# Second attention in units of 14 steps: mask inside VectorE's maxima, low halves and weighing on GpSimd, shared banks, rows in the scores' ring

### What is the reference?

```python
x = _layernorm(x + _L0_attn_ref(x, ...))
# second attention
q, k, v = heads(x @ Wq + bq), heads(x @ Wk + bk), heads(x @ Wv + bv)
att = einsum('bhqd,bhkd->bhqk', q, k) * scale
att = where(causal, att, -inf)
y = einsum('bhqk,bhkd->bhqd', softmax(att), v)
qc = heads(x @ Wcq + bcq)
kc, vc = heads(ctx @ Wck + bck), heads(ctx @ Wcv + bcv)
attc = einsum('bhqd,bhkd->bhqk', qc, kc) * scale
y = y + einsum('bhqk,bhkd->bhqd', softmax(attc), vc)
x = _layernorm(x + y.reshape(...) @ Wp + bp)
x = _layernorm(experts(x))
```

### What was edited?

A unit has 14 steps in place of 16. The causal mask, formerly added by TensorE, is now a term of VectorE's operation that takes the maxima of causal blocks; each such operation comes with a small memset. The two shortest causal blocks (128 and 256 keys) of both pairs of heads share a bank, in the pass of maxima and in the scores, where one exponential then covers two heads. Projections are copied out of bank a by ScalarE in full precision, and GpSimd makes high and low halves from the copy. ScalarE also copies the turned result out of bank a; VectorE inverts the sums of both parts at once and GpSimd weighs. The rows of maxima go through the ring of the scores in place of bank a, and ScalarE sends them in place of GpSimd. GpSimd's additions of a bias are spread over the clock. The steps of what follows are moved up with the shorter clock (the first upward matmuls of the experts from step 299 to 265).

```diff
         UNITS = GROUPS * B
-        SLOT = 16
-        CLOCK = range(SLOT - 9, SLOT * (UNITS + 4) + 1)
-        CROSS, SELF, MAX, ROWS_AT, SCORE, VALUE, COPY, TURN, ADD = -13, -9, 16, 33, 38, 42, (49, 57), (61, 63), 64
-        FILL = 12
+        SLOT = 14
+        CLOCK = range(SLOT - 9, SLOT * (UNITS + 4) + 8)
+        CROSS, SELF, MAX, ROWS_AT, SCORE, COPY, TURN, ADD = -21, -3, 16, 32, 36, (45, 53), (47, 57), 58
+        VALUE = {4: 0, 6: 1, 7: 2, 8: 3, 10: 4, 12: 5, 14: 6, 16: 7}
+        KEEP = {1: 0, 3: 1, 4: 2, 5: 3}
+        SPLIT_SELF, SPLIT_CROSS = SELF + 3, CROSS + 3
+        FILL = 7
+        BIASED = (FILL + 7, FILL + 14, FILL + 21)
...
-        def max_group(i):
-
-            return i % 2, NT - 1 - i // 4 if i % 2 == 0 else i // 4, i // 2 % 2
+        def blocks(self_blocks):
+
+            return [(0, b, pairs) for b in self_blocks for pairs in (((0,), (1,)) if b in self_blocks[:2] else ((0, 1),))], [
+                (1, b, (pair,)) for b in range(NT) for pair in range(2)]
+
+        own_max, cross_max = blocks(range(NT - 1, -1, -1))
+        MAXIMA = [g for pair in zip(own_max, cross_max) for g in pair] + cross_max[len(own_max):]
+        own_score, cross_score = blocks(range(NT))
+        SCORES = own_score + cross_score
+        assert len(MAXIMA) == len(SCORES) == SLOT
+        MAXIMA_BEFORE = [2 * sum(len(pairs) for _, _, pairs in MAXIMA[:i]) for i in range(SLOT + 1)]
+        PART = S // 2
+
+        def max_bank(u, i, h):
+
+            use = 2 * (SLOT * u + i) + h
+            v, last = divmod((use - 3) // 2, SLOT)
+            pairs = len(MAXIMA[last][2])
+            return bank_m[use % 3], MAXIMA_BEFORE[SLOT] * v + MAXIMA_BEFORE[last] + ((use - 3) % 2 + 1) * pairs if use > 2 else 0
...
-        emptied = {"turn": sm["dve_y"], "cross": sm["dve_cross"], "self": sm["dve_self"], "rows": sm["act_rows"],
+        emptied = {"turn": sm["act_t"], "cross": sm["act_cross"], "self": sm["act_self"],
                    "turn y": ps["act_y"], "product": ps["dve_w"], "turn x": ps["dve_lo"]}
 
         def bank_a_free(pe, name, i):
 
             if (name, i) in before:
                 other, j = before[name, i]
-                pe.wait_ge(emptied[other], j + 1)
+                pe.wait_ge(emptied[other], j + 1 - {"self": 1, "cross": 2}.get(other, 0))
...
             def maximum(u, i):
-                x, qb, pair = max_group(i)
-                keys, mm = (qb + 1) * P if x == 0 else S, [None, None]
+                x, qb, pairs = MAXIMA[i]
+                keys = (qb + 1) * P if x == 0 else S
                 if i == 0:
                     pe.wait_ge(sm["moved"], MOVES * DMA * (u + 1))
                 if i == 0 and u == 0:
                     pe.wait_ge(sm["cst"], 3 * DMA)
-                for h in range(2):
-                    j, o = 32 * u + 2 * i + h, h * FAR
-                    if j > 2:
-                        pe.wait_ge(sm["dve_b"], j - 2)
-                    mm[h] = pe.matmul(bank_m[j % 3][:, 0:keys], q[u % 3][o:o + ROW_M, pair, x, qb * P:(qb + 1) * P],
-                                      k[u % 3][o:o + ROW_M, pair, x, 0:keys], start=True, stop=x == 1)
-                if x == 0:
-                    for n in range(2):
-                        for h in range(2):
-                            j, o = 32 * u + 2 * i + h, h * FAR
-                            mm[h] = pe.matmul(bank_m[j % 3][:, qb * P:(qb + 1) * P], identm[o:o + FAR, n, :],
-                                              tri_q[o:o + FAR, n, :], start=False, stop=n == 1)
-                for h in range(2):
-                    mm[h].then_inc(sm["pe_b"], 1)
+                for n, pair in enumerate(pairs):
+                    for h in range(2):
+                        o, (to, free) = h * FAR, max_bank(u, i, h)
+                        if n == 0 and free > 0:
+                            pe.wait_ge(sm["dve_b"], free)
+                        pe.matmul(to[:, n * PART:n * PART + keys], q[u % 3][o:o + ROW_M, pair, x, qb * P:(qb + 1) * P],
+                                  k[u % 3][o:o + ROW_M, pair, x, 0:keys], start=True, stop=True).then_inc(sm["pe_b"], 1)
 
             def rows(u):
+                use = score_use["rows", u]
                 pe.wait_ge(sm["dve_n"], u + 1)
-                bank_a_free(pe, "rows", u)
-                for qb in range(NT):
-                    mm = pe.matmul(bank_a[0:2 * G2, qb * P:(qb + 1) * P], mx16[:, qb, :], ident16[:, :], start=True, stop=True)
-                mm.then_inc(sm["pe_rows"], 1)
-
-            def score(u, j):
-                x, kb, h = j // 16, j // G2 % NT, j % G2
-                o, first = h % 2 * FAR, kb * P if x == 0 else 0
-                if j == 0:
-                    pe.wait_ge(sm["row"], 2 * DMA * (u + 1))
-                if 32 * u + j > 2:
-                    pe.wait_ge(sm["act_s"], 32 * u + j - 2)
+                if use > 2:
+                    pe.wait_ge(sm["act_s"], use - 2)
                 else:
                     pe.wait_ge(sm["act_f"], FILLS)
-                pe.matmul(bank_s[(32 * u + j) % 3][:, first:], k[u % 3][o:o + ROWS, h // 2, x, kb * P:(kb + 1) * P],
-                          q[u % 3][o:o + ROWS, h // 2, x, first:], start=True, stop=True).then_inc(sm["pe_s"], 1)
+                for qb in range(NT):
+                    mm = pe.matmul(bank_s[use % 3][0:2 * G2, qb * P:(qb + 1) * P], mx16[u % 2][:, qb, :, :].rearrange("p h x -> p (h x)"), ident16[:, :], start=True, stop=True)
+                mm.then_inc(sm["pe_s"], 1)
+
+            def score(u, i):
+                x, kb, pairs = SCORES[i]
+                first = kb * P if x == 0 else 0
+                if i == 0:
+                    pe.wait_ge(sm["row"], 2 * DMA * (u + 1))
+                for n, pair in enumerate(pairs):
+                    for h in range(2):
+                        use, o, at = score_use["score", u, i, h], h * FAR, n * PART if len(pairs) > 1 else first
+                        if n == 0 and use > 2:
+                            pe.wait_ge(sm["act_s"], use - 2)
+                        mm = pe.matmul(bank_s[use % 3][:, at:at + S - first], k[u % 3][o:o + ROWS, pair, x, kb * P:(kb + 1) * P],
+                                       q[u % 3][o:o + ROWS, pair, x, first:], start=True, stop=True)
+                        if pair == pairs[-1]:
+                            mm.then_inc(sm["pe_s"], 1)
...
             def high_self(u):
                 act.wait_ge(sm["pe_self"], u)
-                if u > 0:
-                    act.wait_ge(sm["st_self"], DMA * u)
-                act.activation(nat[:, 0, :], bank_a[:, :], ACT.Identity, bias=bias[:, u % GROUPS:u % GROUPS + 1]
+                if u > 1:
+                    act.wait_ge(sm["dve_self"], u)
+                act.activation(full[0][:, :], bank_a[:, :], ACT.Identity, bias=bias[:, u % GROUPS:u % GROUPS + 1]
                                ).then_inc(sm["act_self"], 1)
 
             def high_cross(u):
                 act.wait_ge(sm["pe_cross"], u - 1)
-                if u > 0:
-                    act.wait_ge(sm["st_cross"], 2 * DMA * u)
+                if u > 2:
+                    act.wait_ge(sm["dve_cross"], u)
                 o = cross_bias(u)
-                act.activation(natc[:, 0, :], bank_a[:, :], ACT.Identity, bias=bias[:, o:o + 1]).then_inc(sm["act_cross"], 1)
+                act.activation(full[1][:, :], bank_a[:, :], ACT.Identity, bias=bias[:, o:o + 1]).then_inc(sm["act_cross"], 1)
 
             def rows(u):
-                act.wait_ge(sm["pe_rows"], u + 1)
+                use = score_use["rows", u]
+                act.wait_ge(sm["pe_s"], use + 1)
                 if u > 0:
                     act.wait_ge(sm["row"], 2 * DMA * u)
-                act.activation(hr[:, :], bank_a[0:2 * G2, :], ACT.Copy).then_inc(sm["act_rows"], 1)
-
-            def exponential(u, j):
-                x, kb, h = j // 16, j // G2 % NT, j % G2
-                first, g = kb * P if x == 0 else 0, j // G2
-                if j % G2 == 0 and 8 * u + g > 3:
+                act.activation(hr[:, :], bank_s[use % 3][0:2 * G2, :], ACT.Copy).then_inc(sm["act_s"], 1)
+
+            def exponential(u, i):
+                x, kb, pairs = SCORES[i]
+                first, g = kb * P if x == 0 else 0, x * NT + kb
+                if pairs[0] == 0 and 8 * u + g > 3:
                     act.wait_ge(sm["pe_o"], 8 * u + g - 3)
-                act.wait_ge(sm["pe_s"], 32 * u + j + 1)
-                act.activation(pt[g % 4][:, h, first:], bank_s[(32 * u + j) % 3][:, first:], ACT.Exp, scale=SC2 / QS
-                               ).then_inc(sm["act_s"], 1)
+                for h in range(2):
+                    use = score_use["score", u, i, h]
+                    act.wait_ge(sm["pe_s"], use + 1)
+                    if len(pairs) > 1:
+                        to, frm = pt[g % 4][:, h::2, first:], bank_s[use % 3][:, :].rearrange("p (a s) -> p a s", a=2)[:, :, 0:S - first]
+                    else:
```

(189 more changed lines are left out.)

59 lines of the change are left out of this document (29 added, 30 removed).

### Where does the old version spend its time?

One profiled execution on the slowest core, in us unless ns is written; L12 is line 12 of the kernel. 1 busy time (PEld: TensorE's weight loads), 2 busy tenths in 40 slices (PEclk: granted clock), 3 DMA queues, 4 the chain that ended last, 5 costly groups with the idle time before them and its releaser, 6 DMA issues.

```text
span 1241.9 us, 25141 instructions
## 1 busy us (share of the span) xinstructions
PE 1167.9 (94%) x8869; PEld 528.7 (43%) x8869; DVE 918.6 (74%) x2368; ACT 820.0 (66%) x1577; POOL 527.8 (43%) x530
## 2 busy tenths in 40 slices
PE   6799999999999999978999999899988999999998
PEld 2234434444444444334422333223323366666666
DVE  3567777777777777877888888898886667656564
ACT  4456666666666666654587786787677866666663
POOL 1977778877888888864211212132111140000000
PEclk9799999999999999999999999899999899999999
DMA  6634333423323333204212122112102331423200
GB/s 215 185 90 115 87 99 83 117 82 83 83 83 81 82 83 83 57 1 100 59 46 81 49 65 66 44 50 81 44 27 70 141 132 68 138 84 131 90 18 17
DMA packets 82482, 102.77 MB, mean 83 GB/s; under 512 B 12626, under 2 KB 74066, under 8 KB 82358
## 3 DMA queue, kind: packets, MB, share of 16 engines
q1 hardware_dynamic: 81174, 100.64, 27.6%
q10 hardware_dynamic: 160, 0.39, 0.1%
q0 software_dynamic: 1024, 0.13, 0.1%
HBM read 65.14 MB, written 10.68 MB: 61 GB/s over the span
## 4 chain that ended last, share of the span: by engine, by line
PE 43%; DVE 8%; ACT 2%; issue 2%; ACTq 0%
PE a_s L1420 10%; PE a_m L1406 7%; PE a_o L1339 7%; DVE a_mx L1733 5%; PE a_m L1294 5%; PE a_s L1321 3%; PE a_a L169 3%; PE a_s L1406 2%; PE a_s L169 1%; PE a_m L1300 1%; PE a_a L1364 1%; ACT a_pt L1553 1%; DVE a_r L1745 0%; DVE a_ys L1749 0%; PE a_a L1347 0%
## 5 line engine op out<-in xcount | busy, mean ns | idle before, releaser
L1733 DVE TENSOR_REDUCE a_mx<-a_m 128x1 f32<-128x512 f32 (+3 forms) x512 | 271.8, 583 | 40.8 <-PE a_m L1294 30.2
L1553 ACT ACTIVATE a_pt<-a_s 128x512 f32<-128x512 f32 (+3 forms) x512 | 235.8, 518 | 85.7 <-PE a_s L1321 84.3
L698 ACT ACTIVATE a_pt<-a_s 128x512 f32<-128x512 f32 x256 | 149.5, 597 | 168.0 <-DVE a_s L846 150.5
L837 DVE CUSTOM_DVE_ANT_0 a_junk<-a_m,a_rtile 128x512 f16<-128x512 f32 x256 | 167.3, 687 | 8.2 <-issue 8.2
L942 POOL TENSOR_TENSOR a_ps<-a_ps,a_pt 128x512 f32<-128x512 f32 x126 | 157.7, 1276 | 0.1
L499 PE MATMUL a_o<-a_pt,a_v 128*64 128x512 f32 x512 | 138.1, 617 | 2.6 <-DVE a_a L851 2.5
L1977 POOL TENSOR_SCALAR_AFFINE_SELECT a_pt<-a_pt 128x512 f32<-128x512 f32 x64 | 40.7, 636 | 199.1 <-ACT a_pt L1553 199.1
L846 DVE TENSOR_TENSOR a_s<-a_s,a_near 128x218 f32<-128x218 f32 (+1 forms) x256 | 106.9, 432 | 18.3 <-PE a_s L490 15.9
L826 DVE TENSOR_TENSOR a_nat<-a_a,a_nat 128x512 f16<-128x512 f32 x64 | 44.3, 692 | 90.5 <-ACT a_nat L670 90.5
L489 PE MATMUL a_s<-a_q,a_k 128*128 128x512 f16 x256 | 100.0, 391 | 8.3 <-issue 3.0
L954 POOL TENSOR_TENSOR x_acc<-x_acc,a_part 128x256 f32<-128x256 f32 x120 | 87.4, 728 | 34.6 <-DVE x_acc L869 34.0
(11 more groups left out here) (305 smaller groups left out, 2615.0 us busy)
## 6 DMA issues: line engine op xcount, KB each, us to landing
a_rtile<-lines SPq DMA_DIRECT2D x32, 448.0 KB, 4.0
a_q<-a_nat SPq DMA_DIRECT2D x192, 64.0 KB
a_k<-a_nat SPq DMA_DIRECT2D x192, 64.0 KB
a_vy<-in_Wa SPq DMA_DIRECT2D x12, 1024.0 KB, 4.9
a_vy<-in_Wb SPq DMA_DIRECT2D x12, 1024.0 KB, 7.4
a_qk<-halves SPq DMA_DIRECT2D x40, 128.0 KB, 2.7
halves<-a_held SPq DMA_DIRECT2D x16, 256.0 KB, 2.2
halves<-a_held SPq DMA_DIRECT2D x32, 128.0 KB, 2.4
```

The source lines that it names most:

```text
L698: act.activation(pt[:, n % RING, ::-1], bank_s[j % 2][:, :], ACT.Exp, scale=SC1 / QS).then_inc(sm["act_s"], 1)
L837: dve.tensor_tensor_reduce(junk[h][:, :], bank_m[h][:, :], rtile[:, u % 3, h, qb * P:qb * P + S], -1 / MAXROW, 3e38, ALU.add, ALU.min, mx[ ...
L1553: act.activation(pt[g % 4][:, h, first:], bank_s[(32 * u + j) % 3][:, first:], ACT.Exp, scale=SC2 / QS).then_inc(sm["act_s"], 1)
L1733: dve.tensor_reduce(mx[u % 2][:, qb, to:to + 1], bank_m[j % 3][:, 0:keys], AX.X, ALU.max).then_inc(sm["dve_b"], 1)
```

### How fast was the old version?

| what | value |
|---|---|
| median of 3 runs | 1243.14 us (1242.01 to 1243.38) |
| span of the profiled execution | 1241.9 us |
| busy over the span: PE, DVE, ACT, POOL | 1167.9, 918.6, 820.0, 527.8 us |
| ScalarE's copies of the rows of maxima (one a unit, 16) | first starts at 604.7 us, last at 947.5 us |
| busy from 720 to 760 us: PE, DVE, ACT, POOL | 38.05, 35.12, 30.16, 8.46 of 40 us |
| longest waits from 640 to 760 us on PE's side | weight loads of the maxima on VectorE's reductions: 45.0 us in 72 waits |
| VectorE's waits there on the matmuls of the maxima | 10.5 us in 20 waits |
| mean granted TensorE clock | 0.979 |

### Did it help?

Run time went down by 1.2%.

The changed kernel takes 1227.36 us (median of 4 runs, 1226.52 to 1229.9) beside 1242.58 us for the kernel before in the same session: a ratio of 0.9875, 95% interval 0.9859 to 0.9891, or 15 us less. The profiled execution has a span of 1225.4 us, against 1241.9 us before.

What follows compares the result with a forecast made beforehand. TensorE and VectorE together were taken to bound the second attention; relieving both would leave TensorE about 20.1 us plus 1.1 us, a 21.2 us unit, 1.65 less, 26 us over 16 units: 1217 us, between 1203 and 1232.

Steps and rivals of the forecast that it cites:

- TensorE and VectorE both bound the stage: Second attention: TensorE busy 21.80 and VectorE 20.53 of 22.85 us a unit, each waiting a little through three banks of maxima.
- Only a change that relieves both shortens the period: Second attention: the 22.85 us unit shortens only if TensorE and VectorE both lose work; forecast about 21.2 us.
- VectorE's masking maximum costs no more than a plain one: Maxima of causal blocks: masking costs little more than a plain maximum, starts 0.62 us apart; memset and accumulator read hide.
- the 0.5 us a unit estimated for short blocks: VectorE's maxima of short blocks: memsets and accumulator reads hide less there, adding an estimated 0.5 us a unit.
- 1.7 was foreseen: VectorE's busy time a unit: from 20.53 to about 18.8 us, losing two subtractions and two weighing products, less short-block costs.
- The mask matmuls: TensorE loses 32 a unit, 217 ns each, overlapping about fourfold: 1.5 to 1.8 us less, leaving about 20.1 us.
- The distance between TensorE's busy time and the period: Second attention: the present 1.1 us between them was assumed to stay, giving a unit of about 21.2 us.
- 26 us foreseen: Second attention: total saving, from 1.65 us less a unit over 16 units.
- its busy time (about 18.5 us a unit): ScalarE in the second attention: from 18.09 to about 18.5 us, losing two copies' overhead and gaining two copies.
- The prediction's window for one unit: One 22.85 us period of the second attention, from which busy times were read: TensorE 21.80, VectorE 20.53, ScalarE 18.09 us.
- the saving of 1.65 us: Second attention: each unit takes about 21.2 us in place of 22.85, applied to all 16 units.
- GpSimd: right, with a reserve: GpSimd in the second attention: busy time rises from 4.3 to about 9 us a unit, far from a bound.

### Why was the prediction right, and two fifths of the gain were missing?

**The main cause.** The kernel became 15 us faster (1242.6 to 1227.4 us, ratio 0.9875) because in the second attention a unit needs less of both TensorE and VectorE: its 16 units follow each other every 21.6 us in place of 22.85, 19.0 us less over 15 periods, of which 3.5 us are lost again at the start and the end of the stage. With the mask matmuls put back on TensorE these 15 periods take 7.1 us more and the kernel 1236.2 us; with the subtractions and the weighing put back on VectorE they take 8.3 us more and the kernel 1241.2 us. The remaining parts of the change (shared banks, 14 steps for 16, the rows in the scores' ring, the shared bank emptied by ScalarE) were never tried by themselves, and the table below says that they matter.

Two plain units in a row, averaged, in us a unit:

| kernel | period | TensorE busy | VectorE busy |
|---|---|---|---|
| before | 21.73 | 20.54 | 19.40 |
| before, with only the mask moved to VectorE | 21.19 | 19.67 | 19.40 |
| changed, VectorE's subtractions and weighing put back | 20.70 | 19.75 | 19.40 |
| changed, mask matmuls put back | 20.98 | 20.01 | 17.64 |
| changed | 20.18 | 19.12 | 17.46 |
| changed, rows sent by GpSimd | 19.53 | 18.79 | 17.46 |

**TensorE and VectorE both bound the stage: right. Only a change that relieves both shortens the period: wrong.** Undoing either relief lengthens the unit, by 0.8 us for the masks and 0.5 us for VectorE's work. But in the first three rows VectorE has the same 19.40 us of work, and the unit takes 21.73, 21.19 and 20.70 us. So with VectorE as loaded as ever, the masks taken off TensorE shorten the unit, and the shared banks and the other parts in the third row shorten it more. VectorE then fills waits that it had: from 640 to 720 us it was busy for 71.4 us before and for 73.5 and 75.5 us in these two kernels. The whole times hide this. The mask moved alone took 1241.5 us beside 1241.2, in runs with a lower granted clock. With VectorE's work put back the kernel took 1241.2 us although its 15 periods are 10.7 us shorter than before, since it reaches the first copy of rows 8.8 us later than the kernel before (41.3 us behind a fixed point in place of 32.5, with a wait of VectorE for GpSimd's high half of 3.8 us among them) and needs 2 us more behind the last one.

**VectorE's masking maximum costs no more than a plain one: right.** Two of 512 keys start 0.62 us apart, recorded with 0.69 each, and the memsets and accumulator reads hide even at 128 keys (0.22 us apart). VectorE's busy time is 19.40 us a unit in the kernel before with and without the mask in it, so the 0.5 us a unit estimated for short blocks is nothing. VectorE lost 1.9 us a unit where 1.7 was foreseen.

**The mask matmuls: too dear in the sum.** The prediction gave them 1.5 to 1.8 us of TensorE's busy time a unit, by a fourfold overlap. Taken out of the kernel before, or put back into the changed one, they are 0.9 us, which is about an eighth of their recorded times (32 of 217 ns) and not a fourth. TensorE's busy time still fell by 1.4 us, so about 0.5 us came from parts of the change that the sum doesn't price. The distance between TensorE's busy time and the period, 1.1 us in the prediction, is 1.2 us before and 1.1 us after.

**The size was off: 26 us foreseen, 15 measured.** The term left out is ScalarE's. The prediction took its busy time (about 18.5 us a unit) and found it below the bound. It left out that the change also gives ScalarE two DMA issues of 0.58 us a unit, which are no busy time in the profile, and which stand between the copy of the rows and the next exponential. With GpSimd sending the rows the kernel took 1219.2 us (ratio 0.9824, 22 us less than before), with one issue in place of two 1220.8 us, and with GpSimd sending and two useless issues put on ScalarE 1226.2 us again. So the issues cost 6 to 8 us. With GpSimd sending, the mean period is 21.15 us, 1.7 us below the 22.85 of before, as was forecast. That this kernel comes so near to the forecast is in part luck: the masks were priced too high, and parts of the change that pay were not priced at all.

The Trainium skill says, on the page "Perfetto Trace Analysis", section "What "DMA-bound" means", that the DMA slice on the issuing engine's track is the making of descriptors and not the data's movement. The trace agrees on the second half: with GpSimd sending, an issue is recorded with 0.53 us and the rows land 1.6 us after it. What the slice is made of no run shows. In this kernel it holds up ScalarE: the next exponential starts only behind it.

**The start of the stage.** From the last reciprocal of the layer norm ahead to the first copy of rows it takes 35.6 us in place of 32.5. The prediction has no term for these 3.1 us, and it counts its saving for 16 units where there are 15 periods between the copies, another 1.65 us. Beginning the fills (turning of inputs and products with the value weights) at the old step, with two in some steps, made the start 3.4 us longer, so their place alone doesn't explain it; the cause stays open.

**A period was read too wide.** The prediction's window for one unit was near the mean, 22.9 us, but a plain unit took 21.73; the mean also holds periods of 24 to 26 us with output products and layer norms. Busy times were thus about 6% high, before and after, and the saving of 1.65 us was set for units of both kinds. The plain ones saved 1.55, the mean one 1.27. A part of the difference is TensorE's clock, granted lower in the first period of the changed kernel, which took 22.2 us, and in the fifth, 21.1 us, while the three between take 20.1 to 20.7: about 3 us over the two, an estimate from these numbers.

**GpSimd: right, with a reserve.** It is busy for 8.0 us a unit where 9 were foreseen, and in the changed kernel the longest waits of TensorE and VectorE don't name it. But its high halves come late enough at the start to hold VectorE up for 4.4 us in one wait, once VectorE makes the low halves.

### What carries over to other kernels?

Add the DMA issues in an engine's stream to its busy time before calling it slack: the page doesn't count them, a wait behind them is shown as a wait for another engine, and on ScalarE 1.2 us of them a unit cost between 6 and 17 us in this kernel, though it was busy for only 74 to 83% of the time. Where two engines are both nearly full, undo each part of the change by itself, and read what it costs in the repeated periods: the whole time of such a kernel mixes in the start, the end and the clock, and made a part worth 0.5 us a unit look worthless. Compare starting points from a fixed instruction ahead of the stage and not from the start of the profile. Size a saving by a plain repeated period, not by the mean of a stage that other work visits.

### What did the runs show of the hardware?

The granted clock of TensorE fell in the changed kernel early in the second attention, where it didn't before. Windows of the kernel before, then of the changed one:

```profile
595.00:614.00 19.00, 17.36 (x139) 9.62 (x138) 16.39 (x33) 10.65 (x18) 4.10 (x4) 1.00 0.11 29
614.00:632.00 18.00, 16.24 (x152) 5.07 (x152) 15.72 (x32) 14.30 (x33) 3.09 (x6) 1.00 0.22 63
```

```profile
595.00:614.00 19.00, 17.56 (x94) 7.72 (x92) 17.55 (x55) 8.60 (x14) 4.07 (x3) 0.83 0.19 58
614.00:632.00 18.00, 17.38 (x105) 4.29 (x104) 12.34 (x49) 11.80 (x25) 6.09 (x8) 0.70 0.12 31
```

The mean grant is 0.70 in the second window, so TensorE spent part of it at 1.2 GHz and the rest at 2.4 GHz; before it was at 2.4 GHz throughout. The grant is already 0.83 in the window ahead, where TensorE's busy time is like that of before (17.56 and 17.36 of 19 us), but with a third fewer matmuls. The profiled executions of all kernels with 14 steps show such a stretch between 600 and 640 us; so, shorter, does the kernel before with the mask moved alone, and not the one with ScalarE sending the rows. What sets it off stays open; no run was made for it. What it costs two profiles of the changed kernel show: the fourth period took 20.11 us at a mean grant of 0.99 in the one and 21.00 us at 0.93 in the other, and the eighth 24.79 us at 1.00 and 26.46 us at 0.85. Over all 15 periods the mean grant is 0.98 before and 0.96 in the changed kernel.

An issue of a DMA within SBUF is recorded with 0.58 us on ScalarE and 0.52 to 0.55 us on GpSimd, and one on ScalarE that covers both halves of the partitions with 0.52 us. The subtraction that makes a low half, 128x512 elements, takes 1.17 us on GpSimd and 0.68 us on VectorE; with it on GpSimd, which has room, the kernel was 11.6 us shorter.
